# The last channel pair of a binary depthwise convolution, both sides in one product, and another order of stores in the DMA queue

### Which function is being tuned?

```python
# x: (16, 112, 112, 256) float32, kernel: (3, 3, 256, 1)
def _gn(v, G=32, eps=1e-5):
    g = v.reshape(B_, H_, W_, G, C_ // G)
    m = jnp.mean(g, axis=(1, 2, 4), keepdims=True)
    s = jnp.var(g, axis=(1, 2, 4), keepdims=True)
    return ((g - m) / jnp.sqrt(s + eps)).reshape(v.shape)

xq = where(_gn(x) >= 0, 1, -1)
kq = where(kernel >= 0, 1, -1)
conv = lax.conv_general_dilated(xq, kq, (1, 1), 'SAME', feature_group_count=256, ...)  # depthwise, 3x3
out = x + conv
```

### Which lines change?

The last pair's two steps (left, then right) are replaced by two joint steps, one for each group of eight channels. A joint step reads flags of both sides from a buffer of its own (112 columns, without the extra edge column), makes 24 products of 112 columns in place of 48 of 56, and its add covers the left and the right side: one instruction where the left slot lies before the right one, otherwise two. The steps of an image stay 32. Stores of the left side start after step 17 in place of 16. In the left turn the first loads come five stores behind in place of three, and pieces 0 to 3 are stored last, behind the loads; the right turn, too, has five stores ahead. The flags run another schedule ahead of the adds (BEHIND), with four buffers in place of five. The matrices built by GpSimd are as many as before.

```diff
-STORE_LEAD = 3
+STORE_LEAD = 5
...
-STEPS = SIDES * PAIRS
+JOINT = 1
+APART = PAIRS - JOINT
+JOINT_END = APART + JOINT * PAIR
+STEPS = JOINT_END + APART
...
-LEAD = 2
-BEHIND = (1, 3, 5, 7, *range(8, PAIRS), *[PAIRS - 1] * 2,
-          *[min(s + LEAD, STEPS - 1) for s in range(PAIRS - 2, STEPS)])
-FLAG_BUFS = 5
+LEAD = 3
+BEHIND = (1, 3, 5, *range(6, APART + PAIR), *[APART + PAIR - 1],
+          *[n for k in range(1, JOINT) for n in [APART + PAIR * (k + 1) - 1] * PAIR],
+          JOINT_END - 1, JOINT_END,
+          *[min(JOINT_END + k, STEPS - 1) for k in (2, 4, *range(5, APART + LEAD))])
+FLAG_BUFS = 4
...
+        joint_flags = sb("joint_flags", [ROWS, PC * W], FP8)
...
             def turn_left(i):
-                sp.wait_ge(added, STEPS * i + PAIRS)
-                order = [*range(AHEAD, PIECES), *range(AHEAD)]
-                for k in range(PIECES + STORE_LEAD):
+                sp.wait_ge(added, STEPS * i + JOINT_END)
+                for k in range(AHEAD, PIECES + STORE_LEAD):
                     if k < PIECES:
-                        store(i, 0, order[k])
-                    n = AHEAD + k - STORE_LEAD
-                    if AHEAD <= n < PIECES and i + 1 < IMAGES:
+                        store(i, 0, k)
+                    n = k - STORE_LEAD
+                    if i + 1 < IMAGES and n >= AHEAD:
                         sp.wait_ge(stored[0][n], 16 * (i + 1))
                         if n + 1 < PIECES:
                             sp.wait_ge(stored[0][n + 1], 16 * (i + 1))
                         load(i + 1, 1, n)
+                for k in range(AHEAD):
+                    store(i, 0, k)
...
+            def both_channel(sums_to, moving, g, c):
+                for dw in (1, 0, 2):
+                    at = g * GROUP_BYTES + (dw * GC + c) * H
+                    lo, hi, off = max(0, 1 - dw), min(W, W + 1 - dw), dw - 1
+                    product = nc.tensor.matmul(sums_to[:, lo:hi], bands[:, at:at + FULL],
+                                               moving[:, lo + off:hi + off],
+                                               start=dw == 1, stop=dw == 2)
+                return product
+
+            def joint_step(i, s):
+                g = PAIR * APART + s - APART
+                first = (g % PAIR) * QUADS
+                pe.wait_ge(bands_ready, BUILDS * SIDES * i + g + 1)
+
+                pe.wait_ge(flags_ready, i * STEPS + APART + PAIR * ((s - APART) // PAIR + 1))
+                pe.wait_ge(added, i * STEPS + s + 1 - CONV_BUFS)
+                pe.nop(nofuse=True)
+                sums_to = conv[s % CONV_BUFS][:, :].rearrange("p (c w) -> p c w", c=GC)
+                for c in range(GC):
+                    product = both_channel(sums_to[:, c, :],
+                                           both_flags()[:, first + c // QC, :, c % QC], g % HELD, c)
+                product.then_inc(conv_ready, 1)
...
+            def joint_flag(i, j, s):
+                side, q = (s - APART) % SIDES, APART + (s - APART) // SIDES
+                if s == APART + 1:
+                    dve.wait_ge(moved, i + 1)
...
+                src = slots[0:H, slot_of(j, side), columns(side), q * PC:(q + 1) * PC]
+                here = both_flags()[0:H, :, side * SW:(side + 1) * SW, :].rearrange(
+                    "p q w c -> p w q c")
+                nc.vector.tensor_tensor(here, src, means_of(q, SW), ALU.is_ge, saturate=False
+                                        ).then_inc(flags_ready, 1)
...
+            def joint_add(i, j, s):
+                g = PAIR * APART + s - APART
+                dve.wait_ge(conv_ready, i * STEPS + s + 1)
+                result = conv[s % CONV_BUFS][0:H, :].rearrange("p (c w) -> p c w", c=GC)
+                result = result[:, :, 0:W].rearrange("p c (d w) -> p d w c", d=SIDES)
+                left, right = [slots[0:H, slot_of(j, side), columns(side), g * GC:(g + 1) * GC]
+                               for side in range(SIDES)]
+                if left.offset < right.offset:
+                    here = bass.AP(left.tensor, left.offset,
+                                   [left.ap[0], [right.offset - left.offset, SIDES], *left.ap[1:]])
+                    nc.vector.tensor_tensor(here, here, result, ALU.add).then_inc(added, 1)
+                else:
+                    nc.vector.tensor_tensor(left, left, result[:, 0], ALU.add)
+                    nc.vector.tensor_tensor(right, right, result[:, 1], ALU.add).then_inc(added, 1)
```

More of the change, by code:

```diff
@@ L154, in step_of, with is_joint, both_flags @@
         def step_of(s):
-            side, t = s // PAIRS, s % PAIRS
-            return side, PAIRS - 1 - t if side else t
+            return (0, s) if s < APART else (1, STEPS - 1 - s)
+        def is_joint(s):
+            return APART <= s < JOINT_END
         def step_flags(s):
-            return flags[:, s % FLAG_BUFS, :].rearrange("p (q w c) -> p q w c", q=PC // QC, c=QC)
+            k = s if s < APART else s - JOINT_END + APART
+            return flags[:, k % FLAG_BUFS, :].rearrange("p (q w c) -> p q w c", q=PC // QC, c=QC)
+        def both_flags():
+            return joint_flags[:, :].rearrange("p (q w c) -> p q w c", q=PC // QC, c=QC)
         block = ctx.enter_context(nc.Block())
@@ L228, in last_right @@
                 for half in range(HALVES):
-                    sp.wait_ge(added, STEPS * i + PAIRS + (half + 1) * HALF_PAIRS)
+                    sp.wait_ge(added, STEPS * (i + 1) - (1 - half) * HALF_PAIRS)
                     first = C // HALVES * (1 - half)
@@ L302, in _ @@
             nc.gpsimd.memset(flags[:, :, :], -0.5).then_inc(constants_ready, 1)
+            nc.gpsimd.memset(joint_flags[:, :], -0.5).then_inc(constants_ready, 1)
             pool.wait_ge(mask_step, MASK_STEPS)
@@ L327, in image @@
                     for n in range(BUILDS):
-                        if n % PAIR == 0:
-                            pool.wait_ge(conv_ready, i * STEPS + side * PAIRS + n // PAIR + 1)
+                        if n % PAIR == 0 and (side == 0 or n >= JOINT * PAIR):
+                            done = side * JOINT_END + (n // PAIR - side * JOINT)
+                            pool.wait_ge(conv_ready, i * STEPS + done + 1)
+                        elif n == 0:
+                            pool.wait_ge(conv_ready, i * STEPS + JOINT_END)
                         build(GROUPS - 1 - HELD - n if side else HELD + n)
@@ L393, in _ @@
             pe.wait_ge(averager_ready, 1)
-            pe.wait_ge(constants_ready, 1)
+            pe.wait_ge(constants_ready, 2)
             pe.wait_ge(pads_ready, 1)
@@ L434, in channel @@
                 return product
+            def both_channel(sums_to, moving, g, c):
[18 more added lines that the diff above has]
+                product.then_inc(conv_ready, 1)
             def step(i, s, after_first):
                 side, q = step_of(s)
-                needed = PAIR * (s % PAIRS + 1)
+                needed = PAIR * (PAIRS - q if side else q + 1)
                 if needed > HELD:
                     pe.wait_ge(bands_ready, BUILDS * (SIDES * i + side) + needed)
-                elif s < PAIRS and not after_first:
+                elif side == 0 and not after_first:
                     pe.wait_ge(bands_ready, needed)
@@ L457, in image @@
                 for s in range(STEPS):
-                    step(i, s, after_first)
+                    if is_joint(s):
+                        joint_step(i, s)
+                    else:
+                        step(i, s, after_first)
                     for b, after in enumerate(AFTER_STEP):
@@ L479, in _, with means_of @@
                                       ).then_inc(pattern_copied[0], 1)
+            def means_of(q, cols):
+                for b, (first, end) in enumerate(BATCHES):
+                    if first <= q < end:
+                        means = averages[b % 2][:, q * PAIR:(q + 1) * PAIR]
+                return means.unsqueeze(1).unsqueeze(3).to_broadcast([H, cols, PAIR, GC])
+            def joint_flag(i, j, s):
+                side, q = (s - APART) % SIDES, APART + (s - APART) // SIDES
+                if s == APART + 1:
+                    dve.wait_ge(moved, i + 1)
+                if side == 0 and q > APART:
+                    dve.wait_ge(conv_ready, i * STEPS + s)
+                    dve.nop(nofuse=True)
+                src = slots[0:H, slot_of(j, side), columns(side), q * PC:(q + 1) * PC]
[3 more added lines that the diff above has]
+                                        ).then_inc(flags_ready, 1)
             def flag(i, j, s):
                 side, q = step_of(s)
-                if s == PAIRS:
-                    dve.wait_ge(moved, i + 1)
+                if s == JOINT_END:
                     dve.wait_ge(edge_loaded, 16 * (i + 1))
@@ L490, in flag @@
                         dve.nop(nofuse=True)
-                    if first <= q < end:
-                        means = averages[b % 2][:, q * PAIR:(q + 1) * PAIR]
```

(20 more changed lines are left out.)

### What does the profiler show before the change?

How to read it: one execution, slowest core, us unless ns; L and a number is a source line. 1 busy time by engine, 2 the same in 40 slices (tenths; PEclk the granted TensorE clock), 3 DMA queues, 4 the chain that set the end, 5 groups by cost and what they waited for, 6 DMA issues and landing times.

```text
span 1292.8 us, 57150 instructions
## 1 busy us (share of the span) xinstructions
PE 900.1 (70%) x24976; PEld 870.8 (67%) x24976; DVE 1059.5 (82%) x1032; ACT 744.2 (58%) x3109; POOL 983.1 (76%) x779
## 2 busy tenths in 40 slices
PE   1476777677677776778686686777677676676773
PEld 0376777677676776667686686767677676676773
DVE  3397998888788887898898788987888798798794
ACT  6992385673737637375673738557275763738500
POOL 7397897777797676897777698776787777699584
PEclk9998888888888797997988778987887898898796
DMA  9749999999899999999999999999999999999849
GB/s 375 312 145 354 397 365 355 359 342 395 322 378 343 343 375 360 404 353 341 378 328 392 352 391 350 334 378 338 394 352 346 366 335 383 337 348 326 295 150 252
DMA packets 134909, 444.12 MB, mean 344 GB/s; under 512 B 14819, under 2 KB 29155, under 8 KB 134662
## 3 DMA queue, kind: packets, MB, share of 16 engines
q1 hardware_dynamic: 134662, 440.47, 92.2%
HBM read 234.89 MB, written 205.52 MB: 341 GB/s over the span
## 4 chain that ended last, share of the span: by engine, by line
PE 37%; DMA 24%; issue 13%; POOL 10%; DVE 7%; SPq 5%; ACT 3%; POOLq 0%; DVEq 0%; ACTq 0%
PE conv L431 35%; DMA out_dram<-slots 17%; POOL bands L316 10%; DMA slots<-x_dram 7%; DVE flags L495 4%; DVE slots L504 3%; SPq L187 3%; ACT slots L345 2%; PE averages L404 2%; SPq L178 2%; ACT waiting L345 1%; POOLq L75 0%; SPq L208 0%; ACT slots L359 0%; SPq L234 0%
## 5 line engine op out<-in xcount | busy, mean ns | idle before, releaser
L316 POOL TENSOR_TENSOR bands<-pattern,word_mask 124x672 int32<-124x672 int32 x745 | 966.7, 1337 | 271.5 <-PE conv L431 267.1
L431 PE MATMUL conv<-flags,bands 124*128 124x56 fp8e4 (+1 forms) x24576 | 847.0, 199 | 306.9 <-issue 257.7
L431 PEld LDWEIGHTS conv<-flags,bands 124*128 124x128 fp8e4 x24576 | 822.9, 104 | 330.5 <-issue 328.4
L345 ACT ACTIVATE slots<-slots 112x320 f32<-112x320 f32 (+1 forms) x1024 | 518.9, 509 | 466.9 <-DMA slots<-x_dram 466.9
L504 DVE TENSOR_TENSOR slots<-slots,conv 112x896 f32<-112x896 f32 x512 | 553.7, 1083 | 158.7 <-PE conv L431 153.4
L495 DVE TENSOR_TENSOR flags<-slots,averages 112x912 fp8e4<-112x912 f32 x512 | 557.2, 1098 | 54.0 <-PE averages L404 53.7
L345 ACT ACTIVATION_READ_ACCUMULATOR slots<-slots 112x1 f32 x1024 | 191.9, 187 | 0.0
L345 ACT ACTIVATE waiting<-waiting 112x128 f32<-112x128 f32 x512 | 149.7, 294 | 0.5
L404 PE MATMUL averages<-sums,averager 112*112 112x2 f32 (+4 forms) x384 | 68.5, 282 | 60.2 <-POOL sums L321 33.1
L404 PEld LDWEIGHTS averages<-sums,averager 112*112 112x112 f32 x384 | 61.7, 231 | 62.8 <-issue 33.7
L345 ACT ACTIVATION_READ_ACCUMULATOR waiting<-waiting 112x1 f32 x512 | 95.7, 187 | 0.0
(11 more groups left out here) (17 smaller groups left out, 5.6 us busy)
## 6 DMA issues: line engine op xcount, KB each, us to landing
out_dram<-slots SPq DMA_DIRECT2D x434, 448.0 KB, 7.2
slots<-x_dram SPq DMA_DIRECT2D x360, 512.0 KB, 7.0
waiting<-x_dram SPq DMA_DIRECT2D x60, 512.0 KB, 6.7
slots<-x_dram SPq DMA_DIRECT2D x24, 448.0 KB, 6.7
out_dram<-slots SPq DMA_DIRECT2D x28, 224.0 KB, 3.7
slots<-x_dram SPq DMA_DIRECT2D x16, 112.0 KB, 5.9
waiting<-x_dram SPq DMA_DIRECT2D x4, 448.0 KB, 9.4
slots<-kern_dram SPq DMA_DIRECT2D x1, 9.0 KB
```

The costliest lines, as they stand in the source:

```text
L316: nc.gpsimd.tensor_tensor(dst, src, msk, ALU.mult).then_inc(bands_ready, 1)
L345: nc.scalar.activation(here, here, ACT.Copy, accum_out=sums[:, part, g:g + 1]).then_inc(sums_ready, 1)
L431: product = nc.tensor.matmul(sums_to[:, lo:hi], bands[:, at:at + FULL], moving[:, lo + off:hi + off], start=dw == 1, stop=dw == 2)
```

### What were the times without the change?

| what | before |
|---|---|
| median of 3 runs | 1300.52 us (1287.28 to 1304.33) |
| the profiled execution's own time | 1294.55 us |
| span of the profile | 1292.8 us |
| busy, PE / PEld / DVE | 900.1 / 870.8 / 1059.5 us |
| busy, ACT / POOL | 744.2 / 983.1 us |
| DMA moved | 444.12 MB, mean 344 GB/s |
| DMA packets of the kernel's own queue, share of 16 engines' span | 92.2% |
| chain that ended last | PE 37%, DMA 24%, issue 13%, POOL 10%, DVE 7% |

### Faster or slower?

Faster: a run takes 2.5% less time than it did.

The changed kernel takes 1264.59 us (median of five runs, 1257.92 to 1283.05) against 1300.52 us before. The ratio is 0.9752, with a 95% interval of 0.9710 to 0.9793, so it is faster by about 2.5%. The ratio and its interval are taken from the fast runs alone, without those over 1.5% above the fastest of their kernel, so it differs a little from the quotient of the two medians (0.972).

What follows compares the result with a forecast made beforehand. Two loops were taken to share the bound: TensorE's steps, and each image's right half loaded, summed and averaged before the next image's products. 20 + 12 - 8 = 24 us saved gave 1277 us, range 1252 to 1303 us.

Steps and rivals of the forecast that it cites:

- the two loops: TensorE working through the steps almost without rest; each image's right half loaded, summed and averaged before the next image's products.
- 20 us for products: On TensorE, 768 fewer products an image save between 35 us (paced by weight load) and 8 us (only gaps).
- 12 us for order: In the DMA queue, left stores moved behind the last right load shorten TensorE's wait for sums; 12 us gained.
- the later left end: Left stores start after one more VectorE add and half a TensorE pair; some 17 us over sixteen images, 8 charged.
- at most 26.9 us: Cap on the order's gain: TensorE's whole wait for the right half's sums in the kernel before.
- The lead of five: Two further stores ahead of the loads give back part of the order's gain, leaving 12 us.
- the forecast's worst case: Products bring only 8 us, earlier loads nothing, the later left end costs its whole 17 us: 1310 us.

### Why was the prediction right, and where its reasoning was not?

**The main cause.** The kernel before runs on two loops of nearly the same length, and the change shortens both. One loop is the work of an image, from VectorE's first compare to its last right add, 75.7 us on average. The other goes from the left side (39.8 us) through the turn, in which it is stored and the next right side loaded (35.4 us), to the next image's first compare (1.8 us, hardly above the 1.5 to 1.7 us that are the least seen): 77.0 us, which was the period. The joint steps shorten the first loop, the new order of the queue shortens the turn to 32.1 us. Put in alone, the joint steps brought a ratio of 0.9967 (0.9931 to 1.0003): the work fell to 73.3 us, but TensorE's waits for the right half's sums rose from 26.9 to 60.8 us. Put in alone, the new order brought 0.9998 (0.9962 to 1.0035): those waits fell to 0.7 us, but with hardly a stop left between images the work was 76.9 us. Together they bring 0.9752, with a work of 75.0 us and a period of 75.4 us. Why the work is longer where VectorE doesn't stop between images is not shown.

**The predicted time.** 1277 us was forecast, 1252 to 1303 us as range, and 1264.59 us were measured. The direction and the range hold; what came, faster by over 2%, had been given a chance of 0.40, and within 2% the larger one, 0.53. That the time lies in the range is partly luck, for the parts are worth about 4 us added up as they stand alone and about 32 us together (0.9752 of 1300 us), and the forecast's 24 us, reached by adding, fell between.

**The step that failed is the sum.** The forecast named the two loops and then added their gains, 20 us for products, 12 us for order, less 8 us for the later left end, as if each came by itself. Alone the joint steps and the new order are worth about 4 and 0 us (what the two ratios above leave of 1300 us), neither told apart from nothing. Where two loops are equally long the time follows the longer one, and what each part is worth depends on the other being there.

**The products, 20 us.** The forecast took this for 768 products fewer, between 35 us, if a wide product takes no longer than a narrow one, and 8 us, if its time follows its columns. The size was right, given the other half. With the changed kernel's joint products split into two of 56 columns again the time was 1284.84 us, a ratio of 0.9891 and some 18 us above the change, give or take 9. In the trace of the changed kernel 24 products of 112 columns took 1.22 us and 48 of 56 columns 1.50 us at the same clock, 51 and 31 ns each, so it was in between indeed. What the forecast left out is the rest of the joint steps: with all products at 56 columns they still bring the new order from 0.9998 to 0.9891, about 14 us. Which part of them does it, the flags' new schedule, the shared adds or the order of the steps, is open, and some of it may be the granted clock (below).

**The order, 12 us, and at most 26.9 us.** The forecast held that storing three left pieces behind the last load can bring no more than the time that TensorE waits for the right half's sums. The bound was wrong. It was taken from the waits of the kernel before, but the joint steps alone raise them to 60.8 us, and the order then leaves 10.0 us of it. With joint steps in both, the order takes the ratio from 0.9967 to 0.9752, about 28 us.

**The lead of five, which was to give part of that back.** It gave nothing back; it is a condition of the gain. With the lead at three and all else as changed the ratio was 0.9990 (0.9954 to 1.0026), since each load then waits some 8 us for a store to land, and the turn takes 34.1 us. The four pieces last are the other condition: with them between the loads again and a lead of five the kernel took 1318.31 us, 1.0186 of the time before, and the turn 35.0 us.

**The later left end, 8 us.** The forecast charged half of one more add of 1083 ns an image. The later end is there: the left side took 39.8 us before, 40.8 us with the joint steps alone and 40.4 us after the change. In the loop of the loads it weighs fully, and with the joint steps alone it is the reason that their shorter turn (34.6 us) moves nothing. Over 15 images 1.0 us make 15 us, near the 17 us of the forecast's worst case; the 0.5 us after the change (before rounding) make 8 us, the 8 us that it charged. What it costs in the finished kernel wasn't tried by itself, for no run kept the old left end with joint products.

**What the forecast did not reckon with: the granted clock.** Where the loads no longer hold the images up, the time goes with TensorE's mean granted clock. The four shortest runs of the changed kernel go from 1270.06 us at 0.864 of the full clock to 1257.92 us at 0.875; those with the new order alone from 1290 to 1303 us at 0.850 to 0.861 to 1280.92 us at 0.873. Runs of different kernels stand at different clocks, so some of the 2.5% may be the clock. Not all of it is: at 0.864 the changed kernel took 1270.06 us, and two later runs of the kernel before at the same clock took 1290.94 and 1301.11 us.

### What carries over to other kernels?

Where the profile shows small waits on two different loops, take each loop's length from the trace, image by image, before adding gains: two changes worth nothing alone can be worth 2.5% together, and a trial of one at a time would have dropped both. The length that a loop shows while it waits for the other is no fixed price either: here the work grew by 1.2 us an image when its stops went away. A wait that is small in the kernel before doesn't bound what removing its cause is worth, if the same change shortens what hides it. In a queue that reuses places, the lead and the order of what needn't be early have to be set together: too short a lead is paid in landings, a long one in the transfers that stand ahead of the last load.

### What did the runs show of the hardware?

In long stretches beside a busy data queue TensorE's gaps without a releaser come after nearly every 126 products, as in the chain of waits of the kernel before with the new order of the queue alone:

```profile
610.36 3.60 PE conv L432 x125
613.97 2.76 issue
616.73 3.67 PE conv L432 x127
620.40 2.38 issue
622.78 3.67 PE conv L432 x126
626.45 2.51 issue
```

126 products and their weight loads are 252 instructions. The DMA summary of the kernel after lists the fetched instructions as a queue of their own (packets, MB, share):

```profile
q8 instruction: 193, 3.16, 0.9%
```

3.16 MB in 193 packets are 16.4 KB each, and 193 packets for 48,416 instructions of TensorE are one for about 251. It fits that each gap is a wait for the next block, beside a data queue that is busy 94% of the time; no run took the blocks away to show it. Where the data queue had stood idle, such a gap is missing: in the timeline of the kernel with the new order alone 240 products run on from 86.15 us (start us, us, what, and in brackets the idle time before), and in its windows view the DMA share of the first half of that stretch, the last number but one, is 0.01 (in the second half it is 0.88).

```profile
86.15 8.18 PE L432 MATMUL conv<-flags,bands 124*128 124x56 fp8e4 x240 [0.93 <-POOL bands L317]
```

```profile
86.15:90.24 4.09, 4.09 (x99) 4.09 (x100) 2.87 (x4) 4.06 (x27) 0.00 (x0) 0.58 0.01 4
```

The Trainium skill ("Runtime: NRT & Kernel Launch", section "Instruction fetch mechanics") says that instructions come in blocks of 256 and that crossing a block is mostly hidden. The size agrees with this trace; that it is hidden agrees with the 240 products beside the idle queue, and beside the busy one it doesn't, if the 2.4 to 2.8 us above are that wait.

The width of a product shows in the windows view of the kernel after: the last step apart, then the first joint one (us, then busy us and instructions of PE, PEld, DVE, ACT and POOL, granted clock, DMA share, GB/s).

```profile
603.04:604.54 1.50, 1.50 (x52) 1.50 (x53) 1.50 (x2) 0.00 (x0) 1.50 (x2) 1.00 1.01 404
604.54:605.76 1.22, 1.22 (x28) 1.21 (x25) 1.13 (x2) 0.00 (x0) 0.94 (x1) 1.00 1.03 410
```

At the full clock a step of 48 products of 56 columns takes 1.50 us, and one of 24 products of 112 columns 1.22 us (the counts include neighbours at the edges). Twice the columns cost 1.6 times the time.
